# Graph similarities and nine threshold halvings moved into the feed-forward stage

**Profiler page.** How to read it: one execution, slowest core, us unless ns; L and a number is a source line. 1 busy time by engine, 2 the same in 40 slices (tenths; PEclk the granted TensorE clock), 3 DMA queues, 4 the chain that set the end, 5 groups by cost and what they waited for, 6 DMA issues and landing times. The chain is left out here.

```text
span 2893.8 us, 34373 instructions
## 1 busy us (share of the span) xinstructions
PE 2060.3 (71%) x12276; PEld 1397.2 (48%) x12308; DVE 1880.0 (65%) x3042; ACT 1168.0 (40%) x2024; POOL 777.1 (27%) x616
## 2 busy tenths in 40 slices
PE   5999995578787848888569999952002688677760
PEld 5777774122222214555357777730002677555540
DVE  3456555467786746999735566547887333688876
ACT  2323222385665634454223232216872112465540
POOL 1212223005969101110012122210000040566654
PEclk7999997598998879999769999987555589999995
DMA  4432231662425020000033332300001100799965
GB/s 138 96 67 60 52 67 45 165 199 80 134 83 147 29 91 0 1 1 1 0 109 67 67 67 45 67 17 0 0 0 45 60 1 0 256 308 303 309 225 166
DMA packets 83672, 258.06 MB, mean 89 GB/s; under 512 B 17312, under 2 KB 18848, under 8 KB 73424
## 3 DMA queue, kind: packets, MB, share of 16 engines
q0 software_dynamic: 29856, 153.33, 17.6%
q1 hardware_dynamic: 52656, 102.62, 12.9%
q10 hardware_dynamic: 1024, 0.26, 0.0%
HBM read 167.51 MB, written 37.79 MB: 71 GB/s over the span
## 5 line engine op out<-in xcount | busy, mean ns | idle before, releaser
L875 DVE TENSOR_REDUCE x_negm<-x_M 128x2 f32<-128x1024 f32 x256 | 309.2, 1223 | 110.5 <-PE x_M L935 110.0
L824 ACT ACTIVATE x_PT<-x_T 128x512 f32<-128x512 f32 x512 | 280.1, 598 | 199.5 <-PE x_T L955 194.2
L317 ACT ACTIVATE L_attn_PT<-L_attn_T 128x512 f32<-128x512 f32 x320 | 175.4, 595 | 360.5 <-PE L_attn_T L519 360.5
L387 DVE TENSOR_REDUCE L_attn_negm<-L_attn_M 128x2 f32<-128x1024 f32 (+1 forms) x192 | 192.0, 1041 | 59.0 <-PE L_attn_M L500 58.5
L224 POOL DMA_DIRECT2D L_attn_QKS<-L_attn_HL x64 | 34.7, 543 | 600.5 <-ACT L_attn_HL L302 566.7
L955 PE MATMUL x_T<-x_QS,x_KS 49*128 49x512 f32 x512 | 141.2, 548 | 62.9 <-ACT x_PT L824 42.6
L517 PE MATMUL L_attn_T<-L_attn_QKS 97*128 97x256 f32 (+3 forms) x512 | 164.8, 384 | 11.7 <-DMA L_attn_QKS<-L_attn_mT 9.4
L1400 PE MATMUL graph_P<-ident,graph_L 128*128 128x128 f32 x64 | 15.7, 428 | 214.8 <-DVE graph_L L1473 209.5
L964 PE MATMUL x_O<-x_PT,x_V 128*32 128x512 f32 x1024 | 156.2, 686 | 7.1 <-issue 7.1
L1421 ACT ACTIVATE graph_seen_a<-graph_SIM,graph_mid 128x512 bf16<-128x512 f32 x200 | 141.4, 708 | 34.3 <-DVE graph_mid L1453 34.3
L955 PEld LDWEIGHTS x_T<-x_QS,x_KS 49*128 49x128 f32 x512 | 52.2, 201 | 210.7 <-ACT x_PT L824 135.1
(11 more groups left out here) (369 smaller groups left out, 5638.2 us busy)
## 6 DMA issues: line engine op xcount, KB each, us to landing
L_attn_QKS<-L_attn_HL SPq DMA_DIRECT2D x192, 128.0 KB, 4.7
L_attn_QKS<-L_attn_HL POOLq DMA_DIRECT2D x192, 128.0 KB, 4.1
moe_y_rows<-slots_YS SPq DMA_DIRECT2D x48, 256.0 KB, 7.8
x_WRAW<-in_w_gateT POOLq DMA_DIRECT2D x8, 1024.0 KB, 7.2
x_QS<-x_xh SPq DMA_DIRECT2D x128, 64.0 KB, 2.3
x_WRAW<-in_w_upT POOLq DMA_DIRECT2D x8, 1024.0 KB, 5.3
x_WRAW<-in_w_downT POOLq DMA_DIRECT2D x8, 1024.0 KB, 6.0
ffn_w<-x_WTER POOLq DMA_DIRECT2D x12, 512.0 KB, 3.2
```

What stands on the lines that cost most here:

```text
L317: ac.activation(PT[:, s, bank], T[:, bank], ACT.Exp, scale=SCALE).then_inc(t_free, 1)
L387: last = ve.tensor_reduce(negm[:, g % 2, h0:h0 + nh, i], src, AX.X, ALU.max, negate=True)
L824: ac.activation(PT[:, s // 4, head(s), :], T[(STEPS_S * g + s) % 3][:], ACT.Exp, scale=SCALE).then_inc(t_free, 1)
L875: ve.tensor_reduce(negm[:, g % 2, u // 4:4:2, u % 4], m[:].rearrange("p (r k) -> p r k", r=2), AX.X, ALU.max, negate=True).then_inc(m_free, 1)
```

**Starting point.**

| | us |
|---|---|
| time, median of 3 runs (lowest to highest) | 2899.99 (2896.42 to 2900.81) |
| time of the profiled execution | 2895.5 |
| its span in the profile | 2893.8 |
| PE busy over the span | 2060.3 (71%) |
| DVE busy | 1880.0 (65%) |
| ACT busy | 1168.0 (40%) |
| POOL busy | 777.1 (27%) |

**Task.**

```python
def _L0_ffn_ref(x, w_gate, w_up, w_down):
    gate = bitlinear(x, w_gate)
    up = bitlinear(x, w_up)
    intermediate = jax.nn.silu(gate) * up
    return h_bitlinear(intermediate, w_down)     # Walsh-Hadamard, quantise, multiply
...
def _L1_xattn_ref(h, adj_raw, Wq, Wk, gamma_raw):        # h = ctx_512 (4, 512, 128), adj_raw = x
    Q = (h @ Wq.T).reshape(b, n, H, d).transpose(0, 2, 1, 3)
    K = (h @ Wk.T).reshape(b, n, H, d).transpose(0, 2, 1, 3)
    sim = jnp.einsum('bhnd,bhmd->bnm', Q, K) / (jnp.sqrt(jnp.float32(d)) * H)
    k = max(1, int(n * TOP_K_RATIO))                     # 153 of 512
    threshold = jax.lax.top_k(sim, k)[0][:, :, -1:]
    sparse_mask = (sim >= threshold).astype(sim.dtype)
    A_learned = jax.nn.sigmoid(sim) * sparse_mask
    A_learned = (A_learned + jnp.swapaxes(A_learned, -1, -2)) * 0.5
    gamma = jax.nn.sigmoid(gamma_raw)
    return (1.0 - gamma) * adj_raw + gamma * A_learned
...
x = _layernorm(x + _L0_ffn_ref(x, L0_ffn_w_gate, L0_ffn_w_up, L0_ffn_w_down), axis=-1)
x = _layernorm(x + _L1_attn_ref(...), axis=-1)
x = _layernorm(x + _L1_xattn_ref(ctx_512, x, L1_xattn_Wq, L1_xattn_Wk, L1_xattn_gamma_raw), axis=-1)
```

**Patch.** The similarities, their minima and maxima, and the first nine of the 25 halvings are made in the feed-forward stage. Its TensorE computes six of twelve units ahead of the steps and six in steps 0 and 1. ScalarE copies them out; VectorE takes the ranges. From step 3 on, ScalarE counts eight tiles in each step by signs, between its third and fourth SiLU (18 windows, two for each halving), and GpSimd updates the intervals. The similarities go to DRAM (4.2 MB), and the graph stage loads them and does the other 16 halvings as before; the sigmoid of gamma stands behind them there.

```diff
@@ stage_ffn, sync
+            sp.dma_start(WQK[:], A["graph_w"]).then_inc(wqk_in, 16)
+            for b in range(NB):
+                sp.dma_start(CT[:, b, :], A["ctxT"][b]).then_inc(ctx_in[b], 16)
             sp.dma_start(WG[:]...).then_inc(gate_in, 16)
...
+            for b in range(NB):
+                sp.wait_ge(unit_taken, 3 * b + 3)
+                sp.dma_start(GR["sim"][b], SIM[:, NT * b:NT * (b + 1), :].rearrange("p i s -> p (i s)")).then_inc(sim_out, 16)
+            sp.wait_ge(sim_out, 16 * NB)
@@ stage_ffn, gpsimd
+            def halve(w):
+                pool.wait_ge(counted, w + 1)
...
+                step(gp.tensor_scalar(take[:, side(w)], count[:, side(w)], S + 1.5 - 2 * GRAPH_TOPK, None, ALU.is_le))
+                step(gp.tensor_tensor(take[:, side(w)], take[:, side(w)], width[:, side(w)], ALU.mult))
+                step(gp.tensor_tensor(low[:, side(w)], low[:, side(w)], take[:, side(w)], ALU.add))
+                step(gp.tensor_scalar(width[:, side(w)], width[:, side(w)], 0.5, None, ALU.mult))
+                step(gp.tensor_tensor(mid[:, side(w)], low[:, side(w)], width[:, side(w)], ALU.add))
+                pool.sem_inc(mid_made, 1)
...
+                if t in (2, 3):
+                    first_mid(t - 2)
+                if t - 2 >= FIRST_WINDOW:
+                    halve(t - 2 - FIRST_WINDOW)
@@ stage_ffn, scalar
+            def count_above(w):
+                act.wait_ge(unit_taken, UNITS)
+                act.wait_ge(mid_made, w + 1)
...
+                for n, t in enumerate(range(NTILE)[side(w)]):
+                    inst = ac.activation(seen[:, n, :], SIM[:, t, :], ACT.Sign, scale=-1.0, bias=mid[:, t:t + 1],
+                                         accum_out=count[:, t:t + 1])
+                inst.then_inc(counted, 1)
...
                 if gated(s):
                     silu(s, 2)
+                if s == 0:
+                    take_unit(HEAD_UNITS + 2)
+                if s >= FIRST_WINDOW:
+                    count_above(s - FIRST_WINDOW)
+                if gated(s):
                     silu(s, 3)
@@ stage_ffn, vector
+            def sim_range(b, v):
+                dve.wait_ge(unit_taken, 3 * b + 2 + v)
+                i = NT * b + 2 * v
+                ve.tensor_reduce(low[:, i:i + 2], SIM[:, i:i + 2, :], AX.X, ALU.min).then_inc(ranged, 1)
+                ve.tensor_reduce(width[:, i:i + 2], SIM[:, i:i + 2, :], AX.X, ALU.max).then_inc(ranged, 1)
@@ stage_ffn, tensor
+            eng.wait_ge(wqk_in, 16)
+            for u in range(HEAD_UNITS):
+                sim_unit(u)
             eng.wait_ge(prep, PREP)
@@ stage_graph
-    E, TOPK, HALVINGS = 128, 153, 25
+    TOPK, HALVINGS = GRAPH_TOPK, GRAPH_HALVINGS - GRAPH_EARLY
...
-            sp.dma_start(CT[:], A["ctxT"].rearrange("b e s -> e b s")).then_inc(q["loaded"], 16)
-            sp.dma_start(WQK[:], A["graph_w"]).then_inc(q["loaded"], 16)
+            for b in (0, 2, 1, 3):
+                sp.dma_start(SIM[:, NT * b:NT * (b + 1), :].rearrange("p i s -> p (i s)"), GR["sim"][b]).then_inc(sim_in[b], 16)
```

More of the change, by code:

```diff
@@ L966, in _, with stage_ffn @@
                     last.then_inc(pv_full, 1)
-def stage_ffn(nc, X, C, A, FW):
+def stage_ffn(nc, X, C, A, FW, GR):
     F = 2048
@@ L1011, in stage_ffn @@
         ITL = sb("ITL", [P, FC, P], F32R)
+        EDIM = 128
+        SIM_SCALE = 1.0 / (32 ** 0.5 * 4)
+        SET = NTILE // 2
+        CT = sb("CT", [P, NB, S], F32)
+        WQK = sb("WQK", [P, 2, EDIM], F32)
+        QK = sb("QK", [P, 2, S], F32)
+        SIM = sb("SIM", [P, NTILE, S], F32)
+        seen = CT[:].rearrange("p b s -> p (b s)").bitcast(BF16).rearrange("p (t s) -> p t s", s=S)
+        low, width = GR["low"], GR["width"]
+        mid, count, take = small("mid", NTILE), small("count", NTILE), small("take", NTILE)
         GU = ps("GU", 2 * BANK)
@@ L1028, in stage_ffn @@
         d_full, d_free = sem("d_full"), sem("d_free")
+        ctx_in, wqk_in = [sem(f"ctx_in{b}") for b in range(NB)], sem("wqk_in")
+        unit_full, unit_taken = sem("unit_full"), sem("unit_taken")
+        ranged, mid_made, counted, halving = sem("ranged"), sem("mid_made"), sem("counted"), sem("halving")
+        sim_out = sem("sim_out")
+        UNITS, HEAD_UNITS = 3 * NB, 6
+        FIRST_WINDOW, WINDOWS = 3, 2 * GRAPH_EARLY
+        HALVE_STEPS, RANGE_STEPS = 5, 3
+        side = lambda w: slice(SET * (w % 2), SET * (w % 2 + 1))
         QSTEPS, PREP = 9, NTILE + 3 + 2
@@ L1051, in _, with first_mid @@
             pool.wait_ge(prep, PREP)
+            def first_mid(w):
+                pool.wait_ge(ranged, 2 * SET // 2 * (w + 1))
+                step = Steps(pool, halving, 0, 2 * RANGE_STEPS)
+                step.n = RANGE_STEPS * w
+                step(gp.tensor_tensor(width[:, side(w)], width[:, side(w)], low[:, side(w)], ALU.subtract))
+                step(gp.tensor_scalar(width[:, side(w)], width[:, side(w)], 0.5, None, ALU.mult))
[3 more added lines that the diff above has]
+                pool.wait_ge(counted, w + 1)
+                step = Steps(pool, halving, 0, 2 * RANGE_STEPS + HALVE_STEPS * WINDOWS)
+                step.n = 2 * RANGE_STEPS + HALVE_STEPS * w
+                step(gp.tensor_scalar(take[:, side(w)], count[:, side(w)], S + 1.5 - 2 * GRAPH_TOPK, None, ALU.is_le))
+                step(gp.tensor_tensor(take[:, side(w)], take[:, side(w)], width[:, side(w)], ALU.mult))
+                step(gp.tensor_tensor(low[:, side(w)], low[:, side(w)], take[:, side(w)], ALU.add))
+                step(gp.tensor_scalar(width[:, side(w)], width[:, side(w)], 0.5, None, ALU.mult))
+                step(gp.tensor_tensor(mid[:, side(w)], low[:, side(w)], width[:, side(w)], ALU.add))
+                pool.sem_inc(mid_made, 1)
             for t in range(NTILE):
@@ L1058, in _, with take_unit @@
                 gp.tensor_scalar(XQ[:], XQF[:], MAGIC, QB - 1, ALU.subtract, ALU.min).then_inc(xq_done, 1)
+                if t in (2, 3):
+                    first_mid(t - 2)
+                if t - 2 >= FIRST_WINDOW:
+                    halve(t - 2 - FIRST_WINDOW)
+            for w in range(NTILE - 2 - FIRST_WINDOW, WINDOWS):
+                halve(w)
         @block.scalar
         def _(act):
+            def take_unit(u):
+                act.wait_ge(unit_full, u + 1)
+                if u % 3 == 0:
+                    inst = ac.activation(QK[:].rearrange("p w s -> p (w s)"), R[u % 2][:], ACT.Copy)
+                else:
+                    i = NT * (u // 3) + 2 * (u % 3 - 1)
+                    inst = ac.activation(SIM[:, i:i + 2, :].rearrange("p i s -> p (i s)"), R[u % 2][:], ACT.Copy,
+                                         scale=SIM_SCALE)
+                inst.then_inc(unit_taken, 1)
+            def count_above(w):
+                act.wait_ge(unit_taken, UNITS)
+                act.wait_ge(mid_made, w + 1)
+                if w:
+                    act.wait_ge(counted, w)
+                for n, t in enumerate(range(NTILE)[side(w)]):
[3 more added lines that the diff above has]
+            for u in range(HEAD_UNITS):
+                take_unit(u)
             act.wait_ge(sign_in, 16)
@@ L1092, in step @@
                     silu(s, 0)
+                if s in (0, 1):
+                    take_unit(HEAD_UNITS + 4 * s)
                 if scaled(s):
@@ L1100, in step @@
                     silu(s, 1)
+                if s in (0, 1):
+                    take_unit(HEAD_UNITS + 4 * s + 1)
                 if scaled(s):
@@ L1111, in step @@
                     silu(s, 2)
+                if s == 0:
[3 more added lines that the diff above has]
+                if gated(s):
                     silu(s, 3)
+                if s == 0:
+                    take_unit(HEAD_UNITS + 3)
             for s in STEPS_F:
                 step(s)
+            for w in range(NTILE + 3 - FIRST_WINDOW, WINDOWS):
+                count_above(w)
         @block.vector
@@ L1128, in _ @@
             pre.done()
-            dve.wait_ge(sign_made, 1)
+            def sim_range(b, v):
[3 more added lines that the diff above has]
+                ve.tensor_reduce(width[:, i:i + 2], SIM[:, i:i + 2, :], AX.X, ALU.max).then_inc(ranged, 1)
             def lower(t, v):
@@ L1166, in step @@
                     gate_up(s, 0)
+                if s in (0, 1):
+                    sim_range(*((1, 1), (3, 0))[s])
                 if scaled(s):
@@ L1174, in step @@
                     gate_up(s, 1)
+                if s in (0, 1):
+                    sim_range(*((2, 0), (3, 1))[s])
                 if scaled(s):
@@ L1197, in step @@
                                    TT[:, 0:256].bitcast(BF16)).then_inc(xqt_made, 1)
+                if s == -1:
+                    sim_range(0, 1)
+                    sim_range(1, 0)
+                if s == 0:
+                    sim_range(2, 1)
                 if scaled(s):
@@ L1211, in step @@
                     ve.bn_stats(stats[:, t, :], XF[:, t, :]).then_inc(stat, 1)
+            sim_range(0, 0)
```

(69 more changed lines are left out.)

**Estimate beforehand.** The two touched stages run one after the other, so savings at the graph stage's head shorten the kernel; VectorE paces the 20 us feed-forward step. 2900 - 63 - 29 + 2.5 + 16 = 2826 us, range 2806 to 2850.

**Effect.** Change in run time: -3.2%.

The changed kernel takes 2809.41 us (median of 4 runs, 2804.83 to 2814.64) against 2899.71 us before (4 runs, 2896.42 to 2900.81): the ratio is 0.9681, 95% interval 0.9653 to 0.9709. That is 90.3 us, where the prediction had 74. The profiled execution took 2814.64 us, at the upper end of the four.

The account below looks back on a forecast made before the run.

Parts of the forecast that it names:

- Nine halvings of 7.04 us, 63 us: Graph stage: the change leaves out nine halvings, each with a period of 7.04 us, saving 63 us.
- The counts are free in the place they were given: Full feed-forward steps: eight counts, 5.75 us, fit ScalarE's idle 8.78 us between third and fourth SiLU, 3 us to spare.
- The rival that would have made the kernel slower: Feed-forward stage: 18 windows (104 us) and a table-load pair each delay the fourth SiLU, about 2965 us; slower 0.05.
- The other fear: Feed-forward steps: the counts fit only if Sign needs no change of ScalarE's table there; no separate size given.
- Loading the similarities, 17 us instead of 46: Graph stage head: loading 4.2 MB at 298 GB/s, 14 us plus 3 us latency, replaces 46.0 us, saving 29 us.
- Gamma's sigmoid behind the loop, 2.5 us back: Graph stage: the sigmoid of gamma now stands behind the halving loop and costs about 2.5 us.
- The first steps show 13 us: Feed-forward head: of about 19 us TensorE and 20 us VectorE work around unfilled steps, 13 us show as cost.
- small disturbances 3 us more: Full feed-forward steps: GpSimd's updates cause small disturbances, costing 3 us.

**Why the prediction was right, and where a step missed.**

**The main cause of the 90 us: work left the graph stage, where each microsecond counts, and filled ScalarE's wait in the feed-forward stage.** The graph stage fell from 292.7 to 197.3 us, and the feed-forward stage that took the work over grew by 2.3 us, from 392.4 to 394.7. Two savings make it up: with the similarities moved alone, the graph stage was 260.6 us, so they give 32.1 us and the nine halvings 63.3.

**Nine halvings of 7.04 us, 63 us.** Right. The halvings fell from 174.2 to 111.3 us, 62.9.

**The counts are free in the place they were given.** Right, for the reason stated: ScalarE waited 8.78 us for TensorE before its fourth SiLU, the eight counts take 5.74 us (1254.60 to 1260.34), and 3.14 us of the wait are left; the step stays at 20.0 us. The rival that would have made the kernel slower, that ScalarE is no free slot, is what happens at another place: with the same counts at the head of ScalarE's step, the step took 26.5 us, the feed-forward stage 89.1 us more, and the kernel 2894.94 us, so that nearly the whole gain was gone. ScalarE does the same work there as here. The price of 2965 us that the prediction gave this rival is not the sum of its terms: 104 us for the windows leave 35 us for 18 pairs of table loads, 1.9 us a pair, where one load takes 1.28 us in the trace. The other fear, a table load around each block of signs, didn't come: one load for SiLU stands in the whole stage. In the trace one count takes 0.71 us, and with the read of its sum between two of them one starts every 0.71 us. By the Trainium skill, page "ScalarE: Activation LUTs", section "What ACT_TABLE_LOAD costs", an activation with immediate scale and bias takes 186 ns plus 0.833 ns an element, and a per-partition operand adds some 93 ns; for 512 elements with the middle as bias that makes an estimated 706 ns. The trace agrees with this duration.

**Loading the similarities, 17 us instead of 46.** The direction was right, the size too cautious: 12.6 us. The prediction took 298 GB/s from a window of 20 us that was not full of transfers (share 0.71). In full stretches the trace of the load shows 403 to 440 GB/s, and the kernel before already had a stretch of 14 us at share 1.00 with 417 GB/s. That is 4.5 us more gain. At that rate 4.2 MB take an estimated 10 us, which leaves 2.6 of the 12.6 us for the start and the end; the prediction had put down 3 us for that, from no row. The Trainium skill, page "HBM Reference", section "Specifications (TRN2)", says that a core that streams alone measures about 425 GB/s. The trace agrees with that.

**Gamma's sigmoid behind the loop, 2.5 us back.** It was 1.3 us: the load of the table takes 1.28 us, and the activation starts 0.01 us behind it.

**The first steps show 13 us, small disturbances 3 us more.** This is the step that failed, by the size of its two terms: the feed-forward stage grew by 2.3 us in place of 16, and only 1.1 us of that arise ahead of the full steps (the fourth SiLU of the same full step comes 192.4 us after the stage's first transfer instead of 191.3). Two things make the difference. First, the clock. In the kernel before, TensorE idled until the first transposes, and its gate and up matmuls ran at a granted clock of 0.68 (the 6 us from the first of them on) and 0.79 (the next 16 us), in parts at 1.2 and in parts at 2.4 GHz. In the changed kernel six similarity units stand ahead of the steps, and the clock is 1.00 when the steps begin. That this is worth something was shown without the change: fifteen spare matmuls in that idle time of the kernel before brought the clock to 1.00 and the stage from 392.4 to 388.2 us, in one run. Measured against that stage the moved work costs 394.7 - 388.2 = 6.5 us; that the clock gives back the same 4.2 us in the changed kernel is inferred from this and was not measured there by itself. Second, 6.5 us is itself less than the 13 that were put down: some 20 us of TensorE and some 20 us of VectorE work stand ahead of the first step and in the waits of the first two. How that splits between the engines was read from no run. The 3 us for GpSimd's updates didn't show at all: a full step is 20.0 us with them and without, and with the similarities moved but neither counts nor updates, the rest of the stage, from the fourth SiLU of one full step to the stage's end, took 202.3 us as it did with them. The other 1.2 us of the 2.3, which lie between that SiLU and the stage's end, are there without the counts too, and their cause stays open.

**The sum.** The stages touched are 93.1 us shorter and the medians 90.3; the 74 us that were forecast missed 4.5 by the load, 1.2 by gamma and 14 by the first steps and the small disturbances. The rest of the gap between 93.1 and 90.3 lies within what stages that weren't touched vary by: the first two took from 1050.8 to 1077.4 us in six profiles, with the same instructions. The three misses all went the same way, so the range of 2806 to 2850 us held the median by only 3 us, at its lower end, and one of the four runs (2804.83 us) lies below it. That it held owes something to luck: the first steps were priced as if little there had slack, and the load by a rate that was too low.

**What to carry to other kernels.**

Look for room for moved work in one engine's longest wait inside a step, and see which engine waits for it next: the same 5.7 us of counts cost nothing behind the third SiLU and 6.5 us a step at the head of ScalarE's step. A stage that runs alone on two engines, like these halvings, is worth emptying into a stage that is paced by another engine, if its inputs are there early. The reload of 4.2 MB cost 12.6 us here; the store lay beside the first steps, which lost 1.1 us in all. Where a transfer's rate is taken from a window, take one that is full of transfers. When spans of single executions are compared, split them at the borders of the stages first, since code that nobody touched can differ by more than the change's smaller terms.

**What the runs showed that was not expected.**

- With ten spare matmuls ahead of the first step the granted TensorE clock had fallen behind a pause of 5.08 us (the gate matmuls took 1.89 us for four); with fifteen it stayed at 1.00 across pauses of 2.93, 1.57 and 1.34 us in the first step (1.04 us for four). The length of one pause alone did not decide: in the kernel before, four gate matmuls behind the same pause of 2.93 us took 1.04 us, and the four up matmuls right behind them 1.85 us.

```profile
1080.31 1.04 PE L1253 MATMUL ffn_GU<-ffn_WG,ffn_XQT 128*128 128x512 bf16 x4 [2.93 <-DVE ffn_INT L1141]
...
1081.19 1.85 PE L1253 MATMUL ffn_GU<-ffn_WU,ffn_XQT 128*128 128x512 bf16 x4
```

- Work put into TensorE's idle time ahead of a stage's first step shortened that stage by 4.2 us.
- A burst on ScalarE at the wrong place cost more than its length, 6.5 us a step for 5.64 us of counts (1280.59 to 1286.23). VectorE waited 5.13 us for ScalarE, and TensorE, which waited 5.07 us in turn, then took 1.94 us for eight transposes that took 1.06 us in the changed kernel; VectorE lost another 1.25 us behind them.
- A transfer from DRAM into SBUF of four times 1 MB ran at 403 to 440 GB/s in the slices that it filled.
- The first two stages, with the same instructions, took from 1050.8 to 1077.4 us.
